# A vision tower's FFN layer 3 over both experts of a pair at once, one bank for both chunks, and one piece of the embedding a step earlier

## The edit

Layer 2 now writes bank c, with the experts on the partition halves: for chunk 0 expert s in half s, for chunk 1 the other way round, so that its four matmuls still use the array's four quadrants. t2 is then by chunk, with both experts of the pair on the 128 partitions, and layer 3 is one matmul of 128 rows and 64 columns for each chunk, both chunks into the two halves of one bank, M0 for even batches and M1 for odd ones. The sum over all eight experts is made there, so `y_copy`, `turn_out` and `out_add` have one bank each: one copy, four transposes, one add of 128x512. A batch is stored by one DMA of 256 KB, from xc or xc2 in turn. layer3(b, 0) waits for the adds of batch b - 2; that of batch 0 no longer for the class token, while that of batch 1 does.

The swapped halves of odd chunks need Wo's odd copy, the bias columns negc2 and the gate's picking matrix in that order: one DMA, two small ScalarE copies and one GpSimd copy more at the start.

In the attention bodies 1 to 5, piece 0 of the embedding goes from step 1 to step 0, ahead of `p_turn`; step 1 keeps piece 1.

```diff
         def l2_bank(b, p):
             if (b, p) == (0, 1):
-                return yP[0]
+                return yP
...
-        yP = [[M0, M1], L1p[1]]
+        yP = [M0, M1]
...
+                    if t == 0 and y_next and not first:
+                        y_piece(b + 2, q, 0)
                     p_turn(b, t, late)
...
-                        for n in ((), (0, 1), (2, 3), (4,), (5,), (6,), (7,), ())[t]:
+                        for n in ((), (0, 1) if first else (1,), (2, 3), (4,), (5,), (6,), (7,), ())[t]:
                             y_piece(b + 2, q, n)
...
                 for c in range(2):
                     for s in range(2):
                         rows = slice(64 * s, 64 * s + 64)
-                        ins = pe.matmul(l2_bank(b, p)[s][64 * c:64 * c + 64, :], W2f[rows, p, :], h1[b % 2][rows, c, p, :], **ON)
-                        if c == 1:
+                        half = 64 * (1 - s if c else s)
+                        ins = pe.matmul(l2_bank(b, p)[c][half:half + 64, :], W2f[rows, p, :], h1[b % 2][rows, c, p, :], **ON)
+                        if s == 1:
                             ins.then_inc(l2_ready, 1)
 
             def layer3(b, j):
                 if j == 0 and b == 0:
+                    pe.wait_ge(t_done, 4)
+                    pe.wait_ge(dve_steps, nth("q_wbc", 1))
+                elif j == 0 and b == 1:
                     pe.wait_ge(oc_done, 1)
-                    pe.wait_ge(dve_steps, nth("q_wbc", 1))
-                elif j == 0 and b < NB - 1:
-                    pe.wait_ge(o_done, at(2 * b))
                 elif j == 0:
-                    pe.wait_ge(h1_done, 8 * NB)
+                    pe.wait_ge(o_done, b - 1)
                 pe.wait_ge(t_done, at(8 * b + 2 * j + 2))
-                for s in range(2):
-                    for c in range(2):
-                        rows = slice(64 * c, 64 * c + 64)
-                        ins = pe.matmul(yP[b // (NB - 1)][c][64 * s:64 * s + 64, :], Wof[rows, 2 * j + s, :], t2[b % 2][2 * j + s][rows, :],
-                                        start=(j == 0), stop=(j == NPAIR - 1), skip_group_check=True)
+                for c in range(2):
+                    ins = pe.matmul(yP[b % 2][64 * c:64 * c + 64, :], Wof[:, 2 * j + c, :], t2[b % 2][2 * j + c],
+                                    start=(j == 0), stop=(j == NPAIR - 1), skip_group_check=True)
                 ins.then_inc(l3_ready, 1)
...
-            def out_add(b, c):
-                dve.wait_ge(tr_ready, at(2 * b + c + 1))
-                dve.wait_ge(hw_done, at(2 * b + c + 2))
-                dve.wait_ge(st_half[c], at(16 * b))
-                y = yP[b // (NB - 1)][c].rearrange("p (t s d) -> p t s d", s=2, d=D)
-                dve.tensor_tensor(O32[c][:, :, :], y[:, :, 0, :], Hb(b, QG * c, QG), ALU.add).then_inc(oa_done, 1)
-                dve.wait_ge(oa_done, at(2 * b + c + 1))
-                dve.tensor_tensor(O32[c][:, :, :], y[:, :, 1, :], O32[c][:, :, :], ALU.add).then_inc(o_done, 1)
+            def out_add(b):
+                dve.wait_ge(tr_ready, at(b + 1))
+                dve.wait_ge(hw_done, at(2 * b + 3))
+                dve.wait_ge(st_out[b % 2], at(16 * (b // 2)))
+                dve.tensor_tensor(O32[b % 2][:, :, :].rearrange("p (c i) d -> p i c d", c=2),
+                                  yP[b % 2].rearrange("p (i c d) -> p i c d", c=2, d=D),
+                                  Hb(b).rearrange("p (c i) d -> p i c d", c=2), ALU.add).then_inc(o_done, 1)
```

More of the change, by code:

```diff
@@ L171, in tower @@
         e2tok = e232[:, :, :].rearrange("p (i c) d -> p c i d", c=2)
-        O32 = [xc[:, QG * i:QG * i + QG, :] for i in range(2)]
+        O32 = [xc, xc2]
         t2 = [[PT[1][:, e, :] for e in range(NEXP)],
@@ L325, in _ @@
                                W2.rearrange("(a s) h k -> s h a k", s=2)[half, :, :, :]).then_inc(ld_ffn, 16)
-            for half in range(2):
-                sp.dma_start(Wof[64 * half:64 * half + 64, :, :], Wo.rearrange("e h k -> h e k")).then_inc(ld_ffn, 16)
+            sp.dma_start(Wof[0:64, :, :], Wo.rearrange("e h k -> h e k")).then_inc(ld_ffn, 16)
+            for s in range(2):
+                sp.dma_start(Wof[64:128, 1 - s:NEXP:2, :], Wo.rearrange("(a s) h k -> s h a k", s=2)[s, :, :, :]).then_inc(ld_ffn, 16)
             sp.wait_ge(pool_steps, nth("wr_z", 1))
@@ L336, in _, with store @@
                 load_x(2 * j + 1, 1)
-            def store(k, b, c):
-                sp.wait_ge(o_done, at(k + 1))
-                dst = out[bass.ds(b, 1), 1 + CH * c:1 + CH * (c + 1), :].rearrange("a (t p) d -> p (a t) d", p=128)
-                sp.dma_start(dst, O32[c][:, :, :]).then_inc(st_half[c], 16)
+            def store(b, q):
+                sp.wait_ge(o_done, at(b + 1))
+                dst = out[bass.ds(b, 1), 1:1 + S, :].rearrange("a (t p) d -> p (a t) d", p=128)
+                sp.dma_start(dst, O32[q][:, :, :]).then_inc(st_out[q], 16)
             sp.wait_ge(oc_done, 1)
             sp.dma_start(out[:, 0, :], Oc[:, :]).then_inc(st_cls, 16)
-            with sp.Fori(0, NB) as b:
-                store(2 * b, b, 0)
-                store(2 * b + 1, b, 1)
-            sp.wait_ge(st_half[0], at(16 * NB))
-            sp.wait_ge(st_half[1], at(16 * NB))
+            with sp.Fori(0, NB // 2) as j:
+                store(2 * j, 0)
+                store(2 * j + 1, 1)
+            sp.wait_ge(st_out[0], at(8 * NB))
+            sp.wait_ge(st_out[1], at(8 * NB))
             sp.wait_ge(st_cls, 16)
@@ L373, in _ @@
             pool.wait_ge(turn_high, 1)
-            for r in range(2):
-                rows = slice(64 * r, 64 * r + 64)
-                pool.tensor_copy(pick[rows, :, :, :], eye2[rows, 0:2 * NEXP].rearrange("p (c a s) -> p a c s", c=2, s=2)[:, :, :, r]
-                                 .unsqueeze(3).to_broadcast([64, NPAIR, 2, D])).then_inc(pool_steps, 1)
-                pool.wait_ge(pool_steps, nth("pick_made", r + 1))
+            pool.tensor_copy(pick[0:64, :, :, :], eye2[0:64, 0:NEXP].rearrange("p (a s) -> p a s", s=2)
+                             .unsqueeze(3).to_broadcast([64, NPAIR, 2, D])).then_inc(pool_steps, 1)
+            for s in range(2):
+                pool.tensor_copy(pick[64:128, :, 1 - s, :], eye2[64:128, NEXP + s:2 * NEXP:2]
+                                 .unsqueeze(2).to_broadcast([64, NPAIR, D])).then_inc(pool_steps, 1)
+            pool.wait_ge(pool_steps, nth("pick_made", 3))
             pool.wait_ge(dve_steps, nth("c_ss", 1))
```

51 lines of the change are left out of this document (23 added, 28 removed).

## What the kernel has to compute

```python
h = tok(x, W)                                    # patches, rfft, @ W.T -> [8, 1024, 64]
h = concatenate([cls_tok, h], axis=1)
h = h + attn(layernorm(h), WQ, WK, WV)           # causal mask, softmax over 1025 tokens
x = layernorm(h)
w = softmax(mean(x, axis=0) @ Wr + br)           # gate of each token: [1025, 8]
a = relu(bn(einsum('bfd,edh->bfeh', x, W1) + b1, ...))
a = relu(bn(einsum('bfeh,ehk->bfek', a, W2) + b2, ...))
y = einsum('bfeh,ehd->bfed', a, Wo) + bo
out = h + einsum('bfed,fe->bfd', y, w)
```

## Baseline

| | us |
|---|---|
| time, median of 3 runs | 404.51 (404.39 to 404.64) |
| the profiled execution: its own time | 404.53 |
| its span, first to last instruction | 402.7 |
| TensorE busy | 370.4 (92%) |
| VectorE busy | 272.1 (68%) |
| ScalarE busy | 207.0 (51%) |
| GpSimd busy | 118.7 (29%) |

### Its profile

How to read it: one execution, slowest core, us unless ns; L and a number is a source line. 1 busy time by engine, 2 the same in 40 slices (tenths; PEclk the granted TensorE clock), 3 DMA queues, 4 the chain that set the end, 5 groups by cost and what they waited for, 6 DMA issues and landing times.

```text
span 402.7 us, 8157 instructions
## 1 busy us (share of the span) xinstructions
PE 370.4 (92%) x2718; PEld 170.9 (42%) x2718; DVE 272.1 (68%) x593; ACT 207.0 (51%) x441; POOL 118.7 (29%) x201
## 2 busy tenths in 40 slices
PE   4789888999999999999999989988999899999985
PEld 3554234445344535435444435434643333333332
DVE  4123848788878878877887897888515365665575
ACT  1023545565546547537637548467536356655511
POOL 6060301514424334334243353334504600000000
PEclk9998999999999999999999999999959999999998
DMA  6999901900900900810000000000000011101112
GB/s 149 220 163 208 194 18 33 179 0 15 197 2 2 203 5 0 181 28 0 0 0 3 2 0 2 0 3 0 2 0 2 2 27 28 28 2 27 28 26 55
DMA packets 29104, 20.45 MB, mean 51 GB/s; under 512 B 12392, under 2 KB 28944, under 8 KB 29072
## 3 DMA queue, kind: packets, MB, share of 16 engines
q1 hardware_dynamic: 28464, 19.91, 24.7%
q10 hardware_dynamic: 608, 0.12, 0.2%
HBM read 17.93 MB, written 2.10 MB: 50 GB/s over the span
## 4 chain that ended last, share of the span: by engine, by line
PE 76%; DVE 9%; issue 7%; ACT 4%; POOL 1%; DMA 1%; POOLq 1%; SPq 0%; DVEq 0%; ACTq 0%
PE Sp L1227 15%; PE PTp L1242 7%; PE Sp L1436 6%; PE MM L1472 6%; PE MM L1181 6%; PE PTp L1456 5%; PE MM L1269 5%; PE MM L1184 5%; DVE rmax L830 3%; PE MM L1277 2%; PE PTp L1213 2%; PE MM L1158 2%; PE MM L1207 2%; PE MM L1162 2%; PE MM L1479 2%
## 5 line engine op out<-in xcount | busy, mean ns | idle before, releaser
L830 DVE TENSOR_REDUCE rmax<-Sp 128x1 f32<-128x1024 f32 x64 | 78.1, 1220 | 28.3 <-PE Sp L1227 28.2
L1227 PE MATMUL Sp<-eT,G 64*64 64x512 f32 x512 | 71.8, 619 | 10.4 <-issue 7.6
L529 ACT ACTIVATE PT<-PTp 128x512 f32<-128x512 f32 (+2 forms) x96 | 43.6, 490 | 34.2 <-PE PTp L1242 33.5
L419 POOL TENSOR_SCALAR_AFFINE_SELECT EP<-EP 128x128 f32<-128x128 f32 x64 | 22.0, 344 | 131.4 <-ACT EP L585 131.4
L842 DVE SCALAR_TENSOR_TENSOR EP<-Sp,EP 128x128 f32<-128x128 f32 (+3 forms) x64 | 48.1, 752 | 3.8 <-ACT EP L588 3.4
L1242 PEld LDWEIGHTS PTp<-ident,EP 128*128 128x128 f32 x288 | 31.6, 143 | 40.7 <-issue 35.2
L1242 PE MATMUL PTp<-ident,EP 128*128 128x128 f32 x288 | 44.8, 283 | 1.8 <-ACT PT L529 1.3
L588 ACT ACTIVATE EP<-Sp,negm 128x128 f32<-128x128 f32 (+6 forms) x56 | 38.8, 693 | 0.0
L585 ACT ACTIVATE EP<-Sp,negm 128x128 f32<-128x128 f32 x64 | 23.8, 371 | 18.1 <-DVE negm L832 17.7
L1269 PE MATMUL MM<-PT,e 128*64 128x512 f32 (+3 forms) x176 | 31.4, 489 | 0.9 <-ACT PT L529 0.7
L1227 PEld LDWEIGHTS Sp<-eT,G 64*64 64x64 f32 x512 | 15.4, 132 | 39.4 <-issue 39.2
(11 more groups left out here) (290 smaller groups left out, 611.3 us busy)
## 6 DMA issues: line engine op xcount, KB each, us to landing
XW<-in_x_dram SPq DMA_DIRECT2D x6, 1024.0 KB, 9.5
X<-in_x_dram SPq DMA_DIRECT2D x6, 1024.0 KB, 9.4
out_dram<-xc SPq DMA_DIRECT2D x16, 128.0 KB, 2.0
XW<-in_x_dram SPq DMA_DIRECT2D x2, 576.0 KB, 9.0
X<-in_x_dram SPq DMA_DIRECT2D x2, 576.0 KB, 14.5
XW<-in_x_dram SPq DMA_DIRECT2D x2, 448.0 KB, 11.8
X<-in_x_dram SPq DMA_DIRECT2D x2, 448.0 KB, 13.2
EP<-in_L_tok_W_dram SPq DMA_DIRECT2D x2, 144.0 KB, 3.1
```

What stands on the lines that cost most here:

```text
L529: return act.activation(dst, src, ACT.Copy)
L830: dve.reduce_max(rmax[:, t:t + 1], Sp[t % 2][:, :], AX).then_inc(max_done, 1)
L1227: ins = pe.matmul(Sp[t % 2][64 * s:64 * s + 64, CH * c:CH * c + CH], G[q][rows, 128 * t + 64 * s:128 * t + 64 * s + 64], eT[q][rows, :], **ON)
```

## A guess before measuring

TensorE was taken as the bound, full in the FFN and waiting in step 0 of the attention bodies. FFN -2.4 and attention -2.9 make -5.3 us against 404.53: 399.2 us, range 396.8 to 402.3.

## Timing with the edit

New time over old: 0.9885, so faster.

| | before | after |
|---|---|---|
| time, median (lowest to highest) | 404.57 us (404.39 to 405.02), 4 runs | 399.73 us (399.34 to 400.16), 4 runs |
| ratio, 95% interval | 1 | 0.9885 (0.9863 to 0.9907) |
| span of the profiled execution | 402.7 | 397.5 |
| its mean granted clock | 0.981 | 0.983 |

The changed kernel is 1.15% faster; 399.2 us was forecast.

A forecast was written before the change was run, and what follows sets the result against it.

The forecast's parts named there:

- Steady loop: FFN, layer 2 of batch 1 to batch 5's output transposes: shape changes outweigh fewer transposes, +0.10 a batch, +0.8 us.
- FFN start: Layer 3 of batch 0 no longer waits for the class-token add, so the layer 2 behind comes earlier: -1.5 us.
- FFN end: From batch 5's output transposes: alternating banks remove an idle, -1.3 us; final copy, transposes, add and larger store, -0.4 us.
- Attention: Bodies 1 to 5: piece 0 fills TensorE's waits in step 0; bodies 2 and 4 gain 0.76, 3 and 5 0.67: -2.9 us.
- VectorE taking over: Rival in the attention bodies: VectorE's chain is late, bodies give nothing, only the FFN gain remains: 402.1 us; 10%.
- Start-up edits: Extra ScalarE and GpSimd copies and a third Wof DMA at the start fit into slack: no cost.
- Layer 2 serialized: Rival in the FFN: two row halves writing one bank cannot run side by side, slots 0.43 become 0.86: 424 us; 5%.
- the sign that the prediction had named: Layer 2 in the FFN: the prediction is wrong if its four slots no longer start together; no size given.
- the half-clock stretch changes: Rival on TensorE's 10.24 us at half clock between attention and FFN: gone, 394 us; a third longer, 400.9; 10%, both sides.
- if the clock row differs: Profile after the change: a different row of TensorE's granted clock would show the prediction wrong; no size given.

The follow-up runs named there:

- the second piece: Changed kernel with embedding pieces 0 and 1 both in step 0, none in step 1: median 405.41 us, ratio to the kernel before 0.9963.

## Afterwards

### Why the prediction was right

- **Steady loop, +0.8: right (+0.9).** The period rose by 0.11 a batch for 0.10. Four transposes less at 0.11 and four shape changes more at 0.10 and 0.05 were the whole trade. The turn moved next to layer 3 confirms one change at 0.14. A forecast that took "half the output transposes" for a gain would have had the sign wrong here.
- **FFN start, -1.5: right (-1.5).** With the wait back, +1.6. Nothing else was late, as the gates' rows had said.
- **FFN end, -1.3 and -0.4: right (-1.65 together).** The wait for the add was worth 1.05 by the earlier trace rows; put back in the changed kernel it costs 0.56, as the add is also shorter. The add's price taken from a gate of the same size (0.71) measured 0.69, and the store landed after 2.6 us, as taken.
- **Attention, -2.9: right (-2.85).** Bodies 2 to 5 gave 0.76, 0.67, 0.76, 0.75, body 5 0.08 more than the 0.67 forecast. VectorE's idle left behind the piece is 0.36 us, forecast 0.4. What the text gave a 10% chance, VectorE taking over, was nearer than it said: the second piece ran into it at once.
- **Start-up edits, nothing.** The first scores came at 32.7 and 32.8 us in two executions of the changed kernel, at 33.4 before, between 33.0 and 34.0 in the nine other kernels with the same start-up edits, and at 33.7 in the two others without. No cost shows beside that scatter, and the -0.7 of the table is scatter too.
- **Layer 2 serialized: no.** Its slots last as before: a layer 2 between blocks is 1.02 us from start to start, of which 0.86 are its two slots of 0.43, and its four matmuls still start together (351.67 to 351.69 in the changed kernel), the sign that the prediction had named. The prediction said of the Trainium skill's rule (TensorEngine Tiling, Gotcha 1, different row tiles not in one PSUM bank at once) that by it the time would be 424 if the hardware waits. It does not wait for row tiles that write different partition halves of the bank.
- **The clock: the mechanism was named, its nature was not.** The prediction gave 10% to "the half-clock stretch changes" and took 10.24 us as a property of the program that the change might alter. The runs show a stretch that begins between 286 and 294 us and whose length differs between executions: 10.24 and 3.41 us in two of the same kernel, 6.83 and 13.65 in others that don't differ ahead of that place. Single executions of one kernel lie up to 9 us apart, more than any term of the sum. The text also left out the stretch at 35.44 us, which stood in the same trace of before and was worth 0.6 to 0.7. By its own sign ("if the clock row differs") the prediction was wrong on this point. The first four runs of after lay within 0.8 us of each other by luck: six later ones spread over 4.6. The forecast of 399.2 took the one length that the profile of before had.

### What to carry to other kernels

Price work that fills idle by the idle, and ask which engine ends the step once it is full: the first piece gained 0.76 us and the next, the same in kind, lost 0.86. An instruction group that costs time may also be the cover for another engine's wait, so moving it away to save a shape change (0.14 us) lost 0.60. And where the granted clock is below full in the profile, look at what TensorE does just ahead of it before tuning anything else: moving four matmuls into 0.55 us of idle there was worth as much as this whole change in the median, though 3 of 25 executions still had a clock as low as most had without it. Such an edit must be judged on many executions, with the span times the clock beside the time.
